# Attention with a gated FFN on eight cores: x tiles turned by transposing DMAs, and a planner that chooses by price

### What does this kernel compute?

```python
def _L0_attn_ref(x, Wc_down, Wq_up, Wkv_up, Wc_proj):
    ...
    latent = x @ Wc_down
    q = (latent @ Wq_up).reshape(Bsz, Tlen, N_HEAD, HEAD_DIM)
    kv = latent @ Wkv_up
    k, v = (kv[..., :HEAD_DIM], kv[..., HEAD_DIM:])
    ...
    att = jnp.einsum('bthd,bsd->bhts', q, k) * scale
    ...
    att = jax.nn.softmax(att, axis=-1)
    y = jnp.einsum('bhts,bsd->bthd', att, v).reshape(Bsz, Tlen, C)
    return y @ Wc_proj

def _L0_ffn_ref(x, w_gate, w_up, w_down):
    ...
    h = jax.nn.silu(gate) * up
    return jnp.einsum('bsh,dh->bsd', h, wd)

xn = _layernorm(x, axis=-1)
s = _L0_attn_ref(xn, ...)
g = _silu(_L0_ffn_ref(xn, ...))
x = x + s * g
```

### What does the change do?

There are three parts.

1. The tiles of groups 4 to 15 (48 of 64) are turned by a transposing DMA on SyncE's queue, straight from `xn` to `xnT`. Their eight TensorE transposes, the PSUM bank and VectorE's copy go away. The DMA waits for `xn` of the tile and for the last readers of the single `xnT`.
2. The planner's estimated durations are replaced throughout (a 512-column VectorE step 608 ns for 690, a turned tile's `xn` 760 for 830, semaphore delays of 285, 230 and 211 ns for 150, 110 and 200, and so on), and it now books a change between score matmuls and full-depth matmuls whenever it occurs (`SWITCH`).
3. The next TensorE step is no longer the first offer that can start. Each offer has a price, and the cheapest is taken: waiting counts `WAIT` per ns; going from full-depth work to scores costs `INTO_HALF`, and more while ScalarE still has over `ACT_LOW` ns of work ahead; going from scores to full-depth work costs `INTO_FULL`; `av` work costs `FEW` for every unit short of seven that is in stock; other work `OTHER`, the FFN `FFN`. Scores are offered one unit at a time. There are two sets of prices, one up to slot 4 and one after it.

```diff
+SWITCH = 95.0
+WAIT = [3.08, 2.81]
+INTO_HALF = [340.0, 128.0]
+INTO_FULL = [874.0, 899.0]
+ACT_LOW = [1187.0, 769.0]
+ACT_HIGH = [1.21, 0.83]
+FEW = [64.0, 81.0]
+OTHER = [424.0, 124.0]
+FFN = [520.0, 253.0]
+SHORT = 5
+NEAR = 3197.0
...
+    def pe(step, cost, after=(), sem=None, name=None, late=0.0, mode="full"):
+        if mode != p.mode:
+            p.T["tensor"] += SWITCH
+            p.mode = mode
+        return p.step("tensor", step, cost, after, sem, 1, name, late)
...
+    def turns():
+        for g in range(PRO, NG):
+            for jj in range(4):
+                j = 4 * g + jj
+                yield lambda: max(ready(xn_tok.get(j)), ready(*xnT_free[0]) if g - 1 in v_tok else INF)
+                p.before["xT", j] = [xn_tok[j]] + xnT_free[0]
+                xnT_tok[j] = xn_free[jj] = p.load("sync", ("xT", j), 512, f"xT{jj}", p.before["xT", j])
+                p.at["xnT", j] = xnT_tok[j]
+                tp_done.add(j)
...
     def gen_group(g):
         evs = []
-        for jj in range(4):
+        if g >= PRO:
+            yield lambda: ready(*[xnT_tok.get(4 * g + jj) for jj in range(4)])
+            evs = [xnT_tok[4 * g + jj] for jj in range(4)]
+        for jj in range(4 if g < PRO else 0):
             j = 4 * g + jj
             yield lambda: max(ready(xn_tok.get(j), t_id), bank_t())
             b, fr = take(("xT", j))
             mm = pe(("xT", j), 56.0 * DK, [xn_tok[j], t_id] + fr, f"fill{b}")
...
-        single = lazy.done or nbuf == 2 and (NU - nu) * 985.0 + SPARE > PE_WORK - p.pe_work + (NU - nu) * 100.0
+        e = 0 if nu < NU and units[nu][0] < SHORT else 1
+        act_left = p.T["scalar"] - t0
+        best = None
+
+        def offer(at, dear, what):
+            nonlocal best
+            if at < INF:
+                dear += max(at - t0, 0.0) * WAIT[e]
+                if best is None or dear < best[0]:
+                    best = (dear, max(at, t0), what)
+
         if nu < NU:
-            n = 0
-            at = 0.0
-            while n < nbuf and nu + n < NU and unit_t(nu + n) < INF:
-                tn = max(unit_t(nu + n), ready(*bufs[n][1]))
-                if n >= (1 if single else 2) and tn > t0:
-                    break
-                at = max(at, tn)
-                n += 1
-            if n >= 2 or n and (single or nu + n == NU or units[nu + n][0] > units[nu][0]):
-                offer(at, ("s", n))
-
-        kept_av = 0
-        while na + kept_av < nu and av_t(na + kept_av) <= t0 and not units[na + kept_av][5]:
-            kept_av += 1
-        if na < nu and (kept_av >= KEEP or units[min(na + kept_av, NU - 1)][5]):
-            offer(av_t(na), ("v", na))
-        for w in work:
-            offer(w.at(), ("w", w))
+            offer(max(unit_t(nu), ready(*bufs[0][1])),
+                  (INTO_HALF[e] if p.mode != "half" else 0.0) + max(act_left - ACT_LOW[e], 0.0) * ACT_HIGH[e], ("s", 1))
+        full = INTO_FULL[e] if p.mode == "half" else 0.0
+        if na < nu:
+            stock = 0
+            while na + stock < nu and av_t(na + stock) <= t0 and not units[na + stock][5]:
+                stock += 1
+            if units[min(na + stock, NU - 1)][5]:
+                stock = PR
+            offer(av_t(na), full + (PR - stock) * FEW[e], ("v", na))
+        for i, w in enumerate(work):
+            offer(w.at(), full + OTHER[e] + i * 10.0, ("w", w))
         if not lazy.done:
-            offer(lazy.at(), ("w", lazy))
-        if na < nu:
-            offer(av_t(na), ("v", na))
+            offer(lazy.at(), full + FFN[e], ("w", lazy))
...
+            elif kind == "xT":
+                j = step[1]
+                for ev in p.before["xT", j]:
+                    sp.wait_ge(*point(ev))
+                s_eng.dma_start_transpose(xnT[:, :, j % 4 * 128:(j % 4 + 1) * 128],
+                                          xn[:, j % 4, :]).then_inc(S[f"xT{j % 4}"], 16)
```

More of the change, by code:

```diff
@@ L43 @@
 INF = 1e18
-PE_WORK = 1191e3
-SPARE = 40e3
-KEEP = 5
+SWITCH = 95.0
[9 more added lines that the diff above has]
+NEAR = 3197.0
+LN_IN = 73.0
+LN_PRO = 4074.0
+SIDE = -235.0
 AVB = 6
@@ L72 @@
     RATE = {"sync": 250.0, "gpsimd": 170.0}
-    LATE = {"tensor": 150.0, "vector": 110.0, "scalar": 200.0, "gpsimd": 150.0, "sync": 0.0}
+    LATE = {"tensor": 285.0, "vector": 230.0, "scalar": 211.0, "gpsimd": 150.0, "sync": 0.0}
     def __init__(self):
@@ L84, in __init__ @@
         self.units = []
-        self.pe_work = 0.0
+        self.mode = "full"
         self.T = {k: 0.0 for k in self.order}
@@ L94, in expect, with step @@
         self.T[engine] = t + cost
-        if engine == "tensor":
-            self.pe_work += cost
         return t + cost
-    def step(self, engine, step, cost=0.0, after=(), sem=None, by=1, name=None):
+    def step(self, engine, step, cost=0.0, after=(), sem=None, by=1, name=None, late=0.0):
         for i, c in enumerate(cost if isinstance(cost, list) else [cost]):
@@ L107, in step @@
             n = self.count[sem] = self.count.get(sem, 0) + by
-            ev = Event(sem, n, t + self.LATE[engine])
+            ev = Event(sem, n, t + self.LATE[engine] + late)
             self.at[name or step] = ev
@@ L214, in ln_tiles @@
             yield lambda j=j: ready(x_tok.get(j))
-            p.step("vector", ("stat0", j), 600.0, [x_tok[j], nrm_tok.get(j - 8)])
+            p.step("vector", ("stat0", j), 608.0, [x_tok[j], nrm_tok.get(j - 8)])
             yield lambda: 0.0
-            b2 = p.step("vector", ("stat1", j), 600.0, [], "stat1")
-            agg = p.step("vector", ("aggr", j), 250.0, [b2], "stat")
+            b2 = p.step("vector", ("stat1", j), 608.0, [], "stat1")
+            agg = p.step("vector", ("aggr", j), 150.0, [b2], "stat")
         yield lambda: 0.0
@@ L226, in ln_tiles @@
             if shared:
-                w = p.step("scalar", ("xn", j), 1150.0, [a, xn_free[j % 4]], "xn_a")
+                w = p.step("scalar", ("xn", j), 1010.0, [a, xn_free[j % 4]], "xn_a")
             else:
-                w = p.step("vector", ("xn", j), 830.0, [a, xn_free[j % 4]], "xn_v")
+                w = p.step("vector", ("xn", j), 760.0, [a, xn_free[j % 4]], "xn_v")
             q = x_place(j)
@@ L248, in make_plan @@
     xnT_free = [[]]
+    xnT_tok = {}
+    def turns():
[7 more added lines that the diff above has]
+                tp_done.add(j)
     own_free = [[], []]
@@ L286, in gen_group @@
         mm = pe(("K", g), DK * mm_cost(512), evs + teff_tok + fr, f"fill{b}")
-        kev = p.step("vector", ("K", g), 690.0, [mm], f"read{b}", name=("kT", g))
+        kev = p.step("vector", ("K", g), 608.0, [mm], f"read{b}", name=("kT", g))
         give(b, [kev])
@@ L293, in gen_group @@
         mm = pe(("V", g), 4 * DK * mm_cost(64), fr, f"fill{b}")
-        vev = p.step("vector", ("V", g), 430.0, [mm, t_cst], f"read{b}", name=("v", g))
+        vev = p.step("vector", ("V", g), 342.0, [mm, t_cst], f"read{b}", name=("v", g))
         give(b, [vev])
@@ L301, in gen_group @@
         ksq_free[0] = mm
-        r = p.step("vector", ("ksum", g), 690.0, [mm], f"read{b}", name=("kmx0", g))
+        r = p.step("vector", ("ksum", g), 608.0, [mm], f"read{b}", name=("kmx0", g))
         give(b, [r])
-        kmx_tok[g] = p.step("vector", ("kmx", g), 110.0, [r, t_cst], "kmx")
+        kmx_tok[g] = p.step("vector", ("kmx", g), 100.0, [r, t_cst], "kmx")
     def gen_q(e):
@@ L317, in gen_q @@
         q_done.add(e)
-        lev = p.step("vector", ("lat", e), 690.0, [mm, lat_free[0]], f"read{b}", name=("latT", e))
+        lev = p.step("vector", ("lat", e), 608.0, [mm, lat_free[0]], f"read{b}", name=("latT", e))
         give(b, [lev])
@@ L328, in gen_q @@
                     yield lambda: 0.0
-            qe = p.step("vector", ("q", e, half), 690.0, [mm, qT_free[par]], f"read{b}", name=("qT", e, half))
+            qe = p.step("vector", ("q", e, half), 608.0, [mm, qT_free[par]], f"read{b}", name=("qT", e, half))
             give(b, [qe])
@@ L338, in gen_q @@
             mm = pe(("qsum", e, half), mm_cost(512), [sq, t_hv] + fr, f"fill{b}")
-            red = p.step("vector", ("qsum", e, half), 690.0, [mm, bnd_free[par]], f"read{b}", name=("qmx", e, half))
+            red = p.step("vector", ("qsum", e, half), 608.0, [mm, bnd_free[par]], f"read{b}", name=("qmx", e, half))
             give(b, [red])
@@ L344, in gen_q @@
         turned = pe(("turn", e), mm_cost(2), [red, t_id] + fr, f"fill{b}")
-        a = p.step("vector", ("turn", e), 265.0, [turned], f"read{b}", name=("bnd0", e))
+        a = p.step("vector", ("turn", e), 105.0, [turned], f"read{b}", name=("bnd0", e))
         give(b, [a])
-        a = p.step("vector", ("bnd1", e), 265.0, [a, kmx_tok[e]], "bnd")
+        a = p.step("vector", ("bnd1", e), 105.0, [a, kmx_tok[e]], "bnd")
         if e < 2:
-            a = p.step("vector", ("root", e), [265.0] * 6, [a, qT_free[par]], "bnd", by=6, name=("nbias", e))
+            a = p.step("vector", ("root", e), [105.0] * 6, [a, qT_free[par]], "bnd", by=6, name=("nbias", e))
```

(50 more changed lines are left out.)

32 lines of the change are left out of this document (11 added, 21 removed).

### Where does the old version spend its time?

One profiled execution on the slowest core, in us unless ns is written; L12 is line 12 of the kernel. 1 busy time (PEld: TensorE's weight loads), 2 busy tenths in 40 slices (PEclk: granted clock), 3 DMA queues, 4 the chain that ended last, 5 costly groups with the idle time before them and its releaser, 6 DMA issues.

```text
span 1421.2 us, 46289 instructions; the slowest of 8 cores (1410.4 to 1421.2 us)
## 1 busy us (share of the span) xinstructions
PE 1334.7 (94%) x17917; PEld 814.4 (57%) x18048; DVE 656.2 (46%) x1216; ACT 1200.0 (84%) x1254; POOL 213.1 (15%) x433
## 2 busy tenths in 40 slices
PE   2689999999898999999999999999999999999998
PEld 2556555656565655656655656555555555555654
DVE  3677677767574463643523443433222323333234
ACT  3576667677788889799798899799999999999996
POOL 2332222222223210100102110100011200000010
PEclk9999999999999999999999999999999999999999
DMA  9846486698967442321333342122314412211121
GB/s 226 155 111 158 107 186 179 135 219 205 226 184 175 132 157 76 106 76 65 123 122 102 98 126 74 61 76 78 96 50 147 127 32 75 76 61 61 42 73 61
DMA packets 64709, 164.79 MB, mean 116 GB/s; under 512 B 7728, under 2 KB 15152, under 8 KB 64496
## 3 DMA queue, kind: packets, MB, share of 16 engines
q1 hardware_dynamic: 52128, 131.01, 28.8%
q0 software_dynamic: 12368, 30.81, 12.7%
HBM read 151.44 MB, written 33.55 MB: 130 GB/s over the span
## 4 chain that ended last, share of the span: by engine, by line
PE 84%; ACT 5%; issue 4%; DMA 3%; DVE 3%; POOL 0%; DVEq 0%; ACTq 0%; POOLq 0%; SPq 0%
PE ps L1075 23%; PE ps L1045 19%; PE ps L1061 18%; PE ps L1089 11%; ACT p_sb L1273 4%; PE ps L1208 4%; DMA h_sb<-wkv 2%; PE ps L1170 2%; PE ps L1131 2%; PE ps L1120 2%; PE ps L1156 1%; DMA xt<-xb 1%; PE ps L1138 1%; PE ps L1197 1%; ACT p_dg L1273 0%
## 5 line engine op out<-in xcount | busy, mean ns | idle before, releaser
L1273 ACT ACTIVATE p_sb<-ps,nbias 128x1024 bf16<-128x1024 f32 x1024 | 1065.8, 1119 | 124.9 <-PE ps L1045 122.7
L1061 PEld LDWEIGHTS ps<-vaug,p_sb 128*128 128x128 bf16 x8192 | 310.5, 97 | 143.5 <-issue 72.4
L1075 PE MATMUL ps<-own_f,wgu_sb 128*128 128x512 bf16 x1536 | 385.4, 380 | 6.3 <-DVE h_sb L1528 2.8
L1061 PE MATMUL ps<-vaug,p_sb 128*128 128x65 bf16 x8192 | 359.7, 194 | 9.4 <-DVE y_sb L1464 3.6
L1045 PE MATMUL ps<-qT,kT 64*128 64x256 bf16 (+1 forms) x4352 | 333.8, 269 | 3.9 <-ACT p_sb L1273 2.6
L1045 PEld LDWEIGHTS ps<-qT,kT 64*128 64x128 bf16 x4352 | 164.4, 94 | 148.1 <-issue 118.7
L1075 PEld LDWEIGHTS ps<-own_f,wgu_sb 128*128 128x128 bf16 x1536 | 128.2, 97 | 137.0 <-issue 28.5
L1089 PE MATMUL ps<-wdr,h_sb 128*128 128x512 bf16 x690 | 182.6, 380 | 10.9 <-issue 4.3
L1507 DVE COPY g_sb<-ps 128x512 f32<-128x512 f32 x96 | 66.2, 690 | 160.4 <-PE ps L1075 160.3
L1089 PEld LDWEIGHTS ps<-wdr,h_sb 128*128 128x128 bf16 x768 | 60.4, 97 | 64.3 <-issue 20.1
L1280 ACT ACTIVATE t_sb<-g_sb 128x512 f32<-128x512 f32 x96 | 60.8, 633 | 42.1 <-DVE g_sb L1507 41.6
(11 more groups left out here) (111 smaller groups left out, 934.4 us busy)
## 6 DMA issues: line engine op xcount, KB each, us to landing
wgu_sb<-wgub SPq DMA_DIRECT2D x72, 512.0 KB, 3.4
xt<-xb SPq DMA_DIRECT2D x57, 512.0 KB, 9.1
wdr<-wdb SPq DMA_DIRECT2D x72, 256.0 KB, 4.9
wgu_sb<-wgu POOLq DMA_DIRECT2D x24, 512.0 KB, 9.3
wgub<-wgu_sb SPq DMA_DIRECT2D x24, 512.0 KB, 8.5
out<-acc_sb POOLq DMA_DIRECT2D x28, 256.0 KB, 4.1
wdr<-wd POOLq DMA_DIRECT2D x24, 256.0 KB, 10.6
wdb<-wdr SPq DMA_DIRECT2D x24, 256.0 KB, 8.7
```

The source lines that it names most:

```text
L1061: mm = eng.matmul(ps[:, c:c + 65], pv[:, blk * 128:(blk + 1) * 128], vaug[:, t + tt, 0:65], start=first and i == 0, stop=last and tt == 1, ...
L1075: mm = eng.matmul(bank(b), wgu[:, s, a, k, :], own_f[:, :, k, :], start=k == 0, stop=k == DK - 1)
L1273: act_eng.activation(dst, src, AF.Exp, bias=nbias[:, e % 2, hg // 2:hg // 2 + 1], scale=0.125).then_inc(S["exp"])
```

### How fast was the old version?

| | |
|---|---|
| time, median of 3 runs | 1423.63 us (1422.6 to 1425.39) |
| the profiled execution's own time | 1422.75 us |
| its span, slowest of 8 cores | 1421.2 us |
| spans of the eight cores | 1410.4 to 1421.2 us |
| TensorE matmul (PE) busy | 1334.7 us, 94% |
| TensorE weight load (PEld) busy | 814.4 us, 57% |
| ScalarE (ACT) busy | 1200.0 us, 84% |
| VectorE (DVE) busy | 656.2 us, 46% |
| GpSimd (POOL) busy | 213.1 us, 15% |
| chain that ended last: share of PE / ACT | 84% / 5% |
| 16 DMA engines | 164.79 MB, mean 116 GB/s |

### Did it help?

The edit cost 0.87% of the run time.

The changed kernel took 1437.43 us (median of 5 runs) beside 1425.39 us for the kernel before: 1.0087 times as long, 95% interval 1.0069 to 1.0105. The ratio leaves out one run of each kernel (1532 and 1536 us) in which cores showed a lower granted clock than in the others. It is slower by 0.9%, and not faster by 1.9%.

A forecast was written before the change was run, and what follows sets the result against it. TensorE was taken to bound the kernel, with ScalarE close behind late in the run. 1423.6 us less 27, less a few for the new order, with a little lost to ScalarE's limit, gave about 1396 us, range 1366 to 1430.

The forecast's parts named there:

- What bounds the kernel: TensorE, busy 187 of 200 us between 300 and 500 us and 198 of 200 late, so time falls only if it loses work.
- The size of the removed work: On TensorE, 384 of 512 transposes go, three quarters of 38.8 us of matmul or 32.0 us of weight loads: 24 to 29 us.
- Their latency will be hidden, a group has tens of microseconds: DMAs join a queue whose engines are 72% busy between 300 and 500 us; four tiles per group were expected in time.
- Little net, 0 to 5 us saved: New choice of TensorE steps: merging a tenth of the bursts saves 9 us, but two score buffers are the rule; 0 to 5 us.
- The prediction's own rival: Scores offered singly split half of the pairs, adding 272 times 0.16 us, 44 us: about 1440 us; slower had chance 0.17.
- The price read before, 0.16 us: Cost each score burst carries beside 0.19 us a unit, estimated from bursts of one unit (0.35 us) and two (0.54 us).

### Why was the prediction wrong?

The forecast was 1396 us, 27 us less, with TensorE's removed transposes as the gain, the DMAs' latency hidden, and the new order worth little. The kernel took 12 us more. The main cause is in two parts of like size: the transposing form of the DMAs cost 18 us and the new order of TensorE's work 14 us, and the removed transposes gave only 20 us.

**What bounds the kernel: right.** TensorE is on the chain that ended last for 77% of the span, and work removed from it comes off. With tiles moved by plain copies (and left unturned) the changed kernel took 0.9961 of the time before, with the tiles turned by TensorE under the same prices, in a plan made anew, 1.0099: 1.4%, 20 us, in which VectorE's copies and the other plan are contained.

**The size of the removed work: too large.** Three quarters of the busy time of the transposes were counted, 24 to 29 us. Their busy time was 63 to 76 ns each. At the pace of an unbroken run, 56 ns between two weight loads, 384 transposes are 21 us, and the runs gave 20.

**"Their latency will be hidden, a group has tens of microseconds": the step that failed first.** It asked when K and V need the tiles, and not what the DMAs do to the others. Even the tiles were not wholly in time: TensorE waited 0.3 us for them on the slowest core and 1.9 to 6.4 us on each of the others. From 300 to 500 us the DMA engines were 72% busy, and 48 transposing DMAs cost up to 2.3 us of all 16 engines and an issue of 1.9 us median, up to 11 us, on SyncE's queue each. The engines became 98% busy. As a mean of the eight cores, TensorE waited 32 us between 150 and 600 us, with plain copies in 2 KB rows 18 us; and between 200 and 500 us it stood at the lower level of its clock, 1.2 GHz, for 12.4 us instead of 0.4, in which matmuls of 512 columns came every 0.42 us instead of 0.215. In one place the path can be followed: an x tile is late, VectorE waits for it in order, and TensorE waits 2.7 us for VectorE, with the lower clock right behind. That this path carries most of the cost is not shown: with plain copies in 256-byte rows VectorE waited 24 us for x tiles, nearly the 27 us of the changed kernel, at 15 us less time.

Plain copies of the same bytes in the same places made the kernel 18 us faster, 1415.7 us; 32 extra transposing DMAs that nobody reads made the kernel before 31 us slower with every other engine's order untouched (each also waited for the one two before it, so this size is an upper one). The transposing form gives back nearly all that TensorE won. The form is what costs: the same bytes in as many 256-byte rows, not transposed, left 1420.3 us.

The Trainium skill's page "Advanced Engine Details and Errata", section "X-Bar Transpose (TRN2)", says that "TRN2 transpose DMAs are as fast as regular DMAs". The traces here don't agree: on the slowest core the 256-byte packets of 48 transposing DMAs took 112 us of all 16 engines (91 to 112 over the cores), those of plain copies of the same size and number 56 us.

**"Little net, 0 to 5 us saved" by the new order: the step that failed second.** With all tiles turned by TensorE, the new durations and prices took 1436.7 us, 1.0099 times before, so the order costs 14 us. The prediction's own rival was that scores offered singly split half of the pairs, 272 more bursts (runs of score matmuls) and 1440 us. In total that isn't what happened: 568 bursts became 587 in the changed kernel, an estimated 5 us, so that the measured time lies near 1440 by chance. But early it is what happened. With the new order alone, 84 score units went in 67 bursts between 100 and 200 us, where the kernel before had 62 units in 31. A burst costs about 0.24 us beyond its matmuls' own pace, 0.11 at its end and 0.13 at its entry, so 36 more are an estimated 9 us, and TensorE lost (waits, changes between scores and other work, lower clock) 9.1 us more in this stretch, and 10 us more by 200 us in all. The price read before, 0.16 us, left the entry out. With the old rule in the first five slots there were 30 bursts in this stretch and the early loss was gone, but the down work ran out before the exps and the end cost 20 us more: 1433.6 us. With it in the first three slots alone, 43 bursts, the kernel took 1425.1 us, 1.0025 times before. From 800 to 1300 us the changed order is the better one, by 9 us of loss; there it has 216 bursts instead of 250.

The Trainium skill's page "TensorEngine Tiling (Array Packing)", section "Key Properties", says that changing the tiling mode drains TensorE. The trace fits this: at the entry of a burst of scores, which use 64 rows, the weight loads stand idle for 0.42 us, and for 0.21 us at its end.

**The sum.** The order +1.0%, the tiles off TensorE −1.4%, the transposing form +1.3%: 0.9%, as measured. The three are differences between successive kernels, so they add up by construction, and each is known to about 0.3%. The chances put 0.76 on faster and 0.17 on slower; the strongest counter-case was sought only in the number of bursts over the whole run, and the DMA stage that was already 72% busy was taken as free.

What stays open: whether the transposing DMAs cost through the engines' time or through the long issues on SyncE's queue, as both fell together when the form was changed; by which waits most of that cost reaches TensorE; whether it matters to the time that plain copies leave other values in K and V; and where, beyond the first 200 us, the rest of the new order's 14 us sits.

### What carries over to other kernels?

Work taken off the bounding engine and given to DMA is priced in the stage where it lands: add its share of the engines and its issue time to what that stage already has, and ask which loads stand behind it, not only when its own data is needed. A planner that chooses by price should be judged stage by stage, since a rule that wins 9 us late can lose 10 early, and a better start is worth nothing if it upsets the balance at the end. A transposing DMA is measured beside a plain copy of the same bytes before it is counted as one.

### What was not expected of the hardware?

- Nine in ten of a transposing DMA's 256-byte packets took 18 ns, as plain ones do, but one in a hundred 0.5 us or more, up to 4.5 us; plain 256-byte packets in the same places never took over 0.06 us on the slowest core and 0.2 us on any.
- On the slowest core the issue of one transposing DMA held SyncE's queue for 1.2 us at least and 11 us at most; plain copies of the same 256 KB in 2 KB rows 0.5 to 1.0 us, in 256-byte rows 0.6 to 12.5 us, with a median of 0.8.
- A late x tile reached TensorE through VectorE, an engine 44% busy: its list is in order, so one wait of 3.5 us stood in front of a copy that freed a PSUM bank.
- TensorE's waits cost more than their own length: right after one of 2.7 us the granted clock was 0.50 from 352.3 to 355.6 us. In the kernel with extra DMAs TensorE stood at that level for 29 us between 200 and 500 us, before for 1.7 us.
